# Loads, layer norm columns, turns of the maxima and registers' products in a four-layer attention kernel

**Profile.** The page is one execution under the profiler, slowest core; times in us unless marked ns, Lnnn a source line. Parts: engine busy times, 40 slices in busy tenths (PEclk is TensorE's granted clock), DMA queues, the critical chain, the costliest instruction groups (busy, mean ns, idle before and its releaser), DMA issues.

```text
span 174.5 us, 2780 instructions
## 1 busy us (share of the span) xinstructions
PE 161.6 (93%) x1020; PEld 104.3 (60%) x1020; DVE 87.7 (50%) x223; ACT 69.5 (40%) x157; POOL 43.7 (25%) x77
## 2 busy tenths in 40 slices
PE   6799979999979999999998998999999899999991
PEld 2388726755534767655447765776566488666550
DVE  2544457856445489846360024375534424298462
ACT  5153302783223133772135622246560233237720
POOL 7959038801990038000000000250000042000000
PEclk9999999999999999999999999999999999999999
DMA  4999993994246044000000000530000017230001
GB/s 121 262 257 205 197 237 103 287 317 121 10 51 141 4 135 135 0 0 4 0 0 0 0 0 4 158 113 2 4 0 0 0 45 214 91 104 0 4 2 47
DMA packets 12830, 14.71 MB, mean 84 GB/s; under 512 B 3760, under 2 KB 10800, under 8 KB 12800
## 3 DMA queue, kind: packets, MB, share of 16 engines
q1 hardware_dynamic: 8544, 10.90, 25.1%
q0 software_dynamic: 3824, 3.23, 9.7%
q10 hardware_dynamic: 448, 0.39, 0.8%
HBM read 7.96 MB, written 0.20 MB: 47 GB/s over the span
## 4 chain that ended last, share of the span: by engine, by line
PE 77%; DVE 9%; ACT 6%; DMA 4%; issue 2%; POOL 0%; DVEq 0%; ACTq 0%; POOLq 0%
PE PC L963 12%; PE RING L825 9%; PE RING L937 8%; PE PB L974 7%; PE RING L896 4%; DMA QS<-RL 4%; PE RING L1135 3%; PE PA L1141 3%; PE PB L843 3%; PE RING L868 3%; PE PA L1033 2%; PE PC L859 2%; PE RING L870 2%; PE PC L843 2%; PE PB L896 2%
## 5 line engine op out<-in xcount | busy, mean ns | idle before, releaser
L825 PE MATMUL RING<-WARM 128*128 128x512 bf16 x139 | 36.7, 396 | 1.3 <-POOL WARM L350 1.3
L563 ACT ACTIVATE PR<-RING 128x512 f32<-128x512 f32 (+1 forms) x48 | 25.3, 555 | 10.8 <-PE RING L937 10.4
L963 PE MATMUL PC<-PR,VX 128*32 128x256 f32 (+1 forms) x192 | 23.3, 367 | 0.0
L748 DVE TENSOR_REDUCE NM<-RING 128x2 fp32r<-128x512 f32 (+1 forms) x32 | 20.1, 653 | 5.4 <-PE RING L896 5.3
L825 PEld LDWEIGHTS RING<-WARM 128*128 128x128 bf16 x139 | 12.9, 102 | 14.3 <-issue 1.9
L937 PE MATMUL RING<-QS,KS 128*128 128x256 f32 (+1 forms) x96 | 18.5, 298 | 1.2 <-ACT QS L555 0.7
L937 PEld LDWEIGHTS RING<-QS,KS 128*128 128x128 f32 x96 | 13.6, 189 | 7.7 <-issue 5.3
L963 PEld LDWEIGHTS PC<-PR,VX 128*32 128x32 f32 x192 | 9.6, 109 | 8.1 <-ACT PR L563 1.3
L748 DVE TENSOR_REDUCE NM<-PB 128x2 fp32r<-128x512 f32 (+1 forms) x16 | 10.5, 654 | 7.2 <-PE PB L896 6.9
L755 DVE STREAM_TRANSPOSE TURNED_U<-PC 128x256 f32<-128x256 f32 x12 | 5.4, 450 | 15.9 <-PE PC L963 15.9
L393 POOL DMA_DIRECT2D KS<-KH x4 | 2.1, 537 | 43.2 <-ACT KH L497 43.1
(11 more groups left out here) (164 smaller groups left out, 261.6 us busy)
## 6 DMA issues: line engine op xcount, KB each, us to landing
WQKV<-in_w SPq DMA_DIRECT2D x2, 576.0 KB, 7.8
WO<-in_wo SPq DMA_DIRECT2D x4, 288.0 KB, 9.9
W<-in_ff SPq DMA_DIRECT2D x2, 576.0 KB, 7.9
WQKV<-in_w SPq DMA_DIRECT2D x2, 432.0 KB, 6.3
KS<-in_hot POOLq DMA_DIRECT2D x4, 192.0 KB, 9.6
KS<-KH SPq DMA_DIRECT2D x4, 192.0 KB, 5.7
QS<-QHL POOLq DMA_DIRECT2D x12, 64.0 KB, 5.7
QS<-RH SPq DMA_DIRECT2D x12, 64.0 KB, 2.6
```

Source lines behind the costliest of these rows:

```text
L563: A(PR[:, h % NPR, 0:n], exponents(l, h)[:, 0:n], ACT.Exp).then_inc(sem("probs"), 1)
L748: V.tensor_reduce(NM[1 if h < EARLY else g % 2][:, :, h % GH], MAXIMA[h % 3][:, 0:2 * n_keys].rearrange("p (q k) -> p q k", q=2), AX.X, AL ...
L825: M(bank, WARM[:, 0:P], WARM[:, :], start=True, stop=True)
L963: ins = M(columns(h)[:, reach(l, k)], VX[:, k, h, :], half(PR[:, h % NPR, :], l, k), start=(k == 0 and l != 2), stop=(k == 1), skip_group_ ...
```

**Old kernel.**

- time, median of 3 runs: 176.99 us (176.25 to 177.67)
- profiled execution: time, span: 176.29 us, 174.5 us
- granted TensorE clock, mean: 1.00
- busy: TensorE, VectorE, ScalarE, GpSimd: 161.6, 87.7, 69.5, 43.7 us
- moved by DMA in the execution: 14.71 MB
- chain that ended last: TensorE, VectorE, ScalarE, DMA: 77%, 9%, 6%, 4% of the span

**Task.**

```
layer 0: attention with relative row and column terms: softmax(q k' + rel_h + rel_w) v, then a projection
layer 1: layer norm, attention with rotary q and k and one bias for the same row and one for other rows,
         projection, residual; layer norm, 192 -> 768 gelu -> 192, residual
layer 2: attention within a 7x7 neighbourhood and over 16 registers (learned extra keys and values,
         products of a 16x192 table with the layer's weights), then a projection
layer 3: as layer 0
layer norm: (x - mean) * rsqrt(var + 1e-5) * g + b, over the 192 channels of each place
```

**Change tried.**

- Loads: the four broadcast writes of the table's rows into KS become one copy on ScalarE and one on VectorE from the loaded table; the zero rows of QS are set by GpSimd, and the ones fill 4 partitions of KS where they filled 16. The values' biases (vb) are one row where they were 128. Layer 0's output weights, layer 2's weights and the registers' table move to the later loads.
- Layer norm: the variance is computed as two columns of 128 places, its reciprocal root is worked out there, and two matmuls with the identity spread it over 96 partitions again.
- Turns: six per layer (heads 0; 1; 2, 3; 4, 5; 6, 7; 8 to 11) in two banks, where there were four; seven copies where there were six; TensorE's order in the loop is changed, and three fillers go.
- Registers' products: from layer 0 to the start of layer 1; their layout for the values (8 VectorE instructions) goes behind the first group's normalisation in layer 1.

```diff
 DMA_WARM = (18, 3, 0, 8)
-EARLY = 2
+TURNS = ((0,), (1,), (2, 3), (4, 5), (6, 7), (8, 9, 10, 11))
+COPIES = ((0,), (1,), (2, 3), (4, 5), (6, 7), (8, 9), (10, 11))
+TURN_OF = {h: t for t, heads in enumerate(TURNS) for h in heads}
+COPY_OF = {h: c for c, heads in enumerate(COPIES) for h in heads}
+REG_SLOTS = (2, 6, 10)
 AFTER_MAXIMA = (8, 9)
-MOVED_AFTER = {0: (2,), 3: (4, 6), 6: (8,), 7: (10,)}
+COPIED_AFTER = {1: 2, 2: 3, 4: 4, 6: 5, 7: 6}
...
+        def turn_bank(t):
+
+            return PC[1] if t in (1, 3) else PA
...
-        loads = [("x", X, "xT"), ("gavg", GAVG, "gavg"), ("vecs", VECS, "vecs"), ("w0", WQKV[0], "w0"),
-                 ("qbias", QBIAS, "qbias"), ("relt", RELT, "relt"), ("vb", VB, "vb"), ("w2", WQKV[2], "w2"), ("regt", REGT, "regt")]
-        loads += [("pcol", PCOL, "pcol"), ("wo0", WO[0], "wo0"),
-                 ("hot", HOT, "hot"), ("abt", ABT, "abt")]
+        loads = [("x", X, "xT"), ("gavg", GAVG, "gavg"), ("vecs", VECS, "vecs"), ("w0", WQKV[0], "w0"), ("hot", HOT, "hot"),
+                 ("qbias", QBIAS, "qbias"), ("relt", RELT, "relt"), ("vb", VB, "vb"), ("pcol", PCOL, "pcol"), ("abt", ABT, "abt")]
         later_loads = [
-                 ("w1", WQKV[1], "w1"), ("wp", WP, "wp"),
+                 ("wo0", WO[0], "wo0"), ("w2", WQKV[2], "w2"), ("regt", REGT, "regt"), ("w1", WQKV[1], "w1"), ("wp", WP, "wp"),
                  ("rope", ROPE, "rope"), ("wo1", WO[1], "wo1"), ("ff1", W1, "ff1"), ("ff2", W2, "ff2"),
...
+                if l == 0:
+                    sync.wait_ge(sem("hot rows"), 2)
                 for block in (Q_HIGH, Q_LOW):
                     move("kh", rows_of(KS, block, KEY0, REG1), KH[:, :, :], "k stack")
...
-            for block in (ROW_HIGH, COL_HIGH, ROW_LOW, COL_LOW):
-                pool.dma_start(rows_of(KS, block, KEY0, REG1),
-                               a["hot"][FREE + block:P:BLOCKS, None, :].to_broadcast([HD, NH, T])).then_inc(sem("hot rows"), 16)
-            pool.dma_start(KS[0:FREE, :, KEY0:REG1 + NREG], a["ones"]).then_inc(sem("zero rows"), 16)
-            pool.dma_start(QS[0][0:FREE, :, :], a["zeros"]).then_inc(sem("zero rows"), 16)
+            g.memset(QS[0][0:FREE, :, :].bitcast(F32), 0.0).then_inc(sem("zero rows"), 1)
...
-            scale_keys("w2", WQKV[2])
+
+            pool.wait_ge(sem("hot rows"), 2)
+            pool.dma_start(KS[0:GH, :, KEY0:REG1 + NREG], a["ones"]).then_inc(sem("one rows"), 16)
...
+                    scale_keys("w2", WQKV[2])
...
+            def hot_rows():
+
+                loaded(act, "hot")
+                A(KS[:, 0:HOT_HALF, KEY0:REG1], HOT[:, None, :].to_broadcast([P, HOT_HALF, T]), ACT.Copy)\
+                    .then_inc(sem("hot rows"), 1)
+
+            def register_keys():
+                act.wait_ge(sem("kr psum"), 1)
+                for i in range(NC):
+                    A(KRF[:, i, :], RINGS[0][1][0:CC, i * NREG:(i + 1) * NREG], ACT.Identity,
+                      bias=vec("bk2", i)).then_inc(sem("kr f"), 1)
...
-                A(Y0[:, :], PB[0:CC, 0:T], ACT.Ln, bias=EPS[0:CC, :]).then_inc(sem("ln ln"), 1)
+                A(Y0[:, :], PB[:, 0:2], ACT.Ln, bias=EPS[:, :]).then_inc(sem("ln ln"), 1)
                 act.wait_ge(*upto("ln ln", t, 1))
                 A(Y0[:, :], Y0[:, :], ACT.Exp, scale=-0.5).then_inc(sem("ln y0"), 1)
...
-            def early_maxima(l):
-
-                act.wait_ge(*upto("early psum", l, 1))
-                A(QS[l % 2][0:GH, 0:2, :], PA[0:GH, None, 0:T].to_broadcast([GH, 2, T]), ACT.Copy).then_inc(sem("early"), 1)
-
-            def maxima(l, first):
-
-                act.wait_ge(*upto("mt psum", l, first // GH + 1))
-                A(QS[l % 2][0:GH, first:first + 2, :], PA[0:GH, None, 0:T].to_broadcast([GH, 2, T]), ACT.Copy)\
-                    .then_inc(sem("mt"), 1)
+            def maxima(l, c):
+
+                heads = COPIES[c]
+                t = TURN_OF[heads[0]]
+                act.wait_ge(*upto("mt psum", l, t + 1))
+                A(QS[l % 2][0:GH, heads[0]:heads[-1] + 1, :], turn_bank(t)[0:GH, None, 0:T].to_broadcast([GH, len(heads), T]),
+                  ACT.Copy).then_inc(sem("mt"), 1)
...
                 if l == 0:
+                    hot_rows()
                     rel_parts()
                 if l == 1:
+                    register_keys()
                     act.wait_ge(sem("backgrounds"), 7)
                     layer_norm(1)
                 queries_keys(l)
                 value_columns(l)
-                if l == 0:
-                    act.wait_ge(sem("kr psum"), 1)
-                    for i in range(NC):
-                        A(KRF[:, i, :], RINGS[0][1][0:CC, i * NREG:(i + 1) * NREG], ACT.Identity,
-                          bias=vec("bk2", i)).then_inc(sem("kr f"), 1)
-                early_maxima(l)
+                for c in range(2):
+                    maxima(l, c)
                 for h in range(NH):
-                    if l == 2 and h in (EARLY, GH, NH - 2):
+                    if l == 2 and h in REG_SLOTS:
                         reg_probs(l, h // GH)
                     probs(l, h)
-                    for first in MOVED_AFTER.get(h, ()):
-                        maxima(l, first)
+                    if h in COPIED_AFTER:
+                        maxima(l, COPIED_AFTER[h])
...
-                V.tensor_scalar(VE[:, :], PB[0:CC, 0:T], LN_EPS, None, ALU.add).then_inc(sem("ln ve"), 1)
+                V.tensor_scalar(VE[:, :], PB[:, 0:2], LN_EPS, None, ALU.add).then_inc(sem("ln ve"), 1)
                 dve.wait_ge(*upto("ln ve", t, 1))
                 dve.wait_ge(*upto("ln y0", t, 1))
                 link(V.tensor_tensor(YN[:, :], Y0[:, :], Y0[:, :], ALU.mult))
                 link(V.scalar_tensor_tensor(out=YN[:, :], in0=YN[:, :], scalar=-0.5, in1=VE[:, :],
                                             op0=ALU.mult, op1=ALU.mult))
-                link(V.scalar_tensor_tensor(out=YN[:, :], in0=YN[:, :], scalar=1.5, in1=Y0[:, :],
-                                            op0=ALU.add, op1=ALU.mult))
+                V.scalar_tensor_tensor(out=YN[:, :], in0=YN[:, :], scalar=1.5, in1=Y0[:, :],
+                                       op0=ALU.add, op1=ALU.mult).then_inc(sem("ln yn"), 1)
+                dve.wait_ge(*upto("ln spread", t, 1))
                 for i in range(NC):
-                    V.tensor_tensor(SQ[:, i, :], DV[:, i, :], YN[:, :], ALU.mult).then_inc(sem("ln t"), 1)
+                    V.tensor_tensor(SQ[:, i, :], DV[:, i, :], PC[0][0:CC, 0:T], ALU.mult).then_inc(sem("ln t"), 1)
...
-                V.tensor_reduce(NM[1 if h < EARLY else g % 2][:, :, h % GH],
+                V.tensor_reduce(NM[:, TURN_OF[h], :, h % GH],
...
+            def hot_rows():
+
+                loaded(dve, "hot")
+                V.tensor_copy(KS[:, HOT_HALF:NH, KEY0:REG1], HOT[:, None, :].to_broadcast([P, NH - HOT_HALF, T]))\
+                    .then_inc(sem("hot rows"), 1)
...
                       "kr parts")
                 dve.wait_ge(sem("vr psum"), 1)
-                loaded(dve, "vb")
-                V.tensor_tensor(VRB[:, :], slot("vr", 0, 0)[:, 0:C], VB[:, 2, :], ALU.add).then_inc(sem("vr"), 1)
+                V.tensor_copy(VRB[:, :], slot("vr", 1, 0)[:, 0:C]).then_inc(sem("vr"), 1)
+
+            def register_values():
+
...
+                    hot_rows()
                     rel_parts()
                 if l == 1:
+                    registers()
                     layer_norm(1)
                 queries_keys(l)
                 if l == 0:
-                    registers()
                     bias_cols()
                 for h in range(NH):
                     maximum(l, h)
                 for g in range(NG):
                     normalised(l, g)
+                    if l == 1 and g == 0:
+                        register_values()
                 dve.wait_ge(*upto("y psum", l, 1))
...
-                elif h == 1 and l == 0:
-                    pe.wait_ge(sem("kr f"), NC)
...
-            def turn_early(l):
-                pe.wait_ge(*upto("max", l, EARLY))
-                pe.wait_ge(sem("idr"), 1)
+            def turn_maxima(l, t):
+                pe.wait_ge(*upto("max", l, TURNS[t][-1] + 1))
+                if t == 0:
+                    pe.wait_ge(sem("idr"), 1)
+                if t == 1 and l not in REL_LAYERS:
+                    pe.wait_ge(*upto("kl", l, NC))
+                if t >= 2:
+                    former = TURNS[t - 1 if t == len(TURNS) - 1 else t - 2]
+                    pe.wait_ge(*upto("mt", l, COPY_OF[former[-1]] + 1))
                 for q in range(2):
-                    ins = M(PA[:, q * P:(q + 1) * P], NM[1][:, q, :], IDR[:, :], start=True, stop=True)
-                ins.then_inc(sem("early psum"), 1)
-
-            def turn_maxima(l, g):
-                pe.wait_ge(*upto("max", l, GH * (g + 1)))
-
-                pe.wait_ge(*(upto("mt", l, 2 * g - 1) if g else upto("early", l, 1)))
-                for q in range(2):
```

(123 more changed lines are left out.)

**Forecast.** TensorE was taken to bound most of the kernel. The sum was 177.0 - 4.5 (layer 0) - 2.6 (layer norms) + 0.8 (registers) - 2.0 (turns) = 168.7 us; the forecast was 168.5 us, range 165.0 to 172.5.

**After the run.** The edit saved 2.7% of the run time.

The changed kernel took 172.11 us (median of 4 runs, 171.44 to 172.13), the kernel before, run beside it, 177.19 us (176.25 to 177.67): a ratio of 0.9729, with a 95% interval of 0.9689 to 0.9769. That is 5.1 us less. Among 20 more executions of the kernel before, run beside the experiments, the twelve with a mean granted clock of 0.998 or more took 176.2 us in the middle and the eight with 0.988 to 0.99 took 177.2, so at full clock the change is worth about 4.1 us (an estimate, 176.2 minus 172.1). The profiled execution took 172.13 us, its span is 170.3 us (174.5 before), both at a clock of 0.997 or more.

The account below looks back on a forecast made before the run.

Parts of the forecast that it names:

- the first cause: Ahead of layer 0's maxima: TensorE stands 7.26 us for the last transfer of relative terms; moved loads and writes shorten it.
- term of 4.5 us for layer 0: Ahead of layer 0's maxima: fewer loads and writes save 4.5 us; layer 3 covers the same wait with 1.83 us.
- term of 2.6 us for the layer norms: Both layer norms: shorter links and variance matmuls, less 0.5 us of spreading, save 1.3 us each, 2.6 in all.
- term of 2.0 us for the turns: The four layers' loops: smaller first turns, fewer fillers and shorter later waits save 0.5 us per layer, 2 in all.
- registers' cost of 0.8 us: Layer 1: the registers' products replace half of the 2.16 us of fillers and outlast them, adding 0.8 us.
- strongest way to a slower end: Layer 0: late row table's copies delay queries 4 us, transfers wait as before, turns and layer norms give nothing; near 182 us.

**Why the prediction was right, and which terms were off.**

The forecast was 168.5 us (its sum gives 168.7) with a range of 165.0 to 172.5, faster at 0.92. The kernel got faster and landed within the range, at its upper end: 5.1 us less instead of 8.5. The direction and the first cause were right, and all three gains were put too high. With the sizes that the runs and traces show, the same sum from 177.0 us ends at 172.9 to 173.2. Most of the rest is probably the clock: at full clock the kernel before took about 176.2 us, so the 177.0 us of the sum held some 0.8 us for which the forecast had no term (an estimate; only one of the runs behind the 177.0 has a clock on record). That the time stayed in the range is luck to that extent.

**The main cause is the one the forecast put first, but the row was misread.** The forecast said that TensorE stands 7.26 us in layer 0 for the last of the transfers that build the stacked queries, behind weight loads, a spread bias and broadcast writes. With those moved or replaced, the maxima start at 23.34 us instead of 26.52, 3.2 us of the 4.2 between the spans. With the loads and the writes both put back into the changed kernel, the transfer took 7.55 us again, the maxima started at 26.85, and the time was 175.5 us (the middle of the seven executions with a mean granted clock of 0.99 or more) against 172.1. But 7.26 us is how long the transfer took. TensorE worked under it, on the registers' products and 18 fillers, and idled 1.41 us. The 3.2 us are this idle time, 1.43 us of registers' products that no longer stand ahead of the fillers, and 0.35 us of an earlier start. So the relief was needed for any gain there, but without the move of the registers' products it would have brought about 1.8 us (an estimate, 3.2 minus 1.43; not run).

**It is the sum of the loads and writes that counts, not one of them.** The forecast listed them together and did not say which mattered. With the loads alone put back the kernel took 172.05 us, with the writes alone 172.8. The queues have an idle stretch from 6.5 to 13.25 us that holds the loads and nearly holds the writes; together they run over it, and the queues are still busy when the transfers are issued. Either half of this part of the change would therefore have brought most of its gain in this kernel with its 18 fillers.

**The term of 4.5 us for layer 0 was mis-sized: 3.2 us came.** The forecast took layer 3, where 8 fillers cover the wait, as its model, and overlooked that layer 0 issues 18. They take 4.06 us and now run to 23.3 us. With 8 fillers a transfer landing at 21.6 us was again the last thing waited for, the maxima started at 21.68 us, 4.8 us earlier than before the change, and the kernel took 170.35 us, 1.8 us less than the changed one.

**The term of 2.6 us for the layer norms was mis-sized: 0.8 us came.** The root on two columns did get short, but the variance matmuls, expected to lose half a microsecond, take 1.15 us as before (1.12): only one column streams, but eight loads of the squares as weights take 1.05 us of that time. The spreading matmuls cost 0.69 us where 0.5 was put. With the layer norm of before put back, the kernel took 172.9 us.

**The term of 2.0 us for the turns was mis-sized: 0.6 us came.** The first exponent was to start 0.8 us earlier; in layer 3 it starts 0.2 us earlier. Layers 1 and 3 even lose 0.1 and 0.2 us. TensorE has hardly a gap in layer 3's loop (busy for 18.2 of 18.95 us from 148 us on), so two more turns use up what three fillers leave; that this is the reason was not tested by itself. With the loops of before put back, the kernel took 172.74 us.

**The registers' cost of 0.8 us was right, but it is half of their account.** The stretch between layers 0 and 1 grew from 2.29 to 3.12 us. The forecast did not name the 1.43 us that their move frees in layer 0 once the transfers are no longer late. The strongest way to a slower end, that the copies would hold layer 0's queries, did not come: the table's copy on ScalarE ran from 7.38 to 8.87 us in its idle time, and the query projections started at 7.73 us against 8.07 before.

Left open: what one half put back costs with 8 fillers, where the transfers and no longer the fillers end last, and what the change gains with the registers' products left in layer 0. Neither was tried.

**What to carry to other kernels.**

A transfer in the chain is not an idle engine: before counting its time as a gain, look at what the waiting engine does under it (here 7.26 us of transfer and 1.41 us of idle TensorE). Fillers that fit a long wait become the wait once it gets shorter: when a transfer is relieved, look whether the row ahead of the next stage has turned from a DMA into fillers. Count bytes against the time left on the queues, not load by load: here 1.2 MB of loads ahead of the critical transfers cost nothing, the writes 0.7 us, and both together 3.4 us. A matmul with one streaming column isn't cheap when its other side has to be loaded as weights (here eight loads took 1.05 us), so price the loads too.

**What the runs showed of the hardware.**

With the loads and the writes both put back into the changed kernel, one profiled execution showed what a long wait costs beyond itself. Windows of that kernel (stretch, its length, busy time of TensorE, its weight loads, VectorE, ScalarE and GpSimd, granted clock, DMA share, GB/s):

```profile
22.80:26.80 4.00, 1.34 (x7) 0.39 (x4) 0.00 (x0) 0.00 (x0) 3.40 (x7) 1.00 0.78 199
26.80:28.00 1.20, 1.15 (x8) 0.89 (x8) 0.61 (x2) 0.00 (x0) 1.00 (x3) 1.00 0.03 11
28.00:31.00 3.00, 3.00 (x15) 2.87 (x14) 2.52 (x5) 1.07 (x3) 1.92 (x3) 0.53 0.54 154
31.00:33.00 2.00, 2.00 (x15) 1.45 (x14) 1.83 (x3) 1.37 (x3) 0.69 (x1) 0.85 1.01 267
```

TensorE was busy for 1.34 of 4.0 us, and from 28 to 31 us, already busy again, it was granted 0.53 of full speed, that is almost all the time the lower level of 1.2 GHz. The first turn's pair of matmuls then took 0.32 us in this kernel's chain against 0.17 in that of the kernel after.

Three of this kernel's ten executions had a mean clock of 0.952 to 0.962 and took 179.0 to 180.8 us; with 1.00 it took 174.45 to 175.46. No trace of those three is kept, so where their clock fell is not shown. The Trainium skill, "TensorE: Matmul & The Clock Gate", section "Part 1: The HAM clock gate", says that the array falls to 1.2 GHz after idling and comes back to 2.4 GHz after sustained work; this trace agrees, with 0.53 after the wait and 1.00 from 33 us on. With 8 fillers in the changed kernel TensorE idled 0.30 us ahead of the loop, and its four executions had a clock of 0.999 to 1.0.
